# A sum of four scaled groups on GpSimd: a tree of two additions in place of a chain of three

## The diff under test

The three additions of 512 elements for a block (first + second, + third, + fourth group) become two: one of 1024 elements that adds groups three and four onto groups one and two in place, and one of 512 that adds the two results into `part`. The first addition waits for all four scaled groups; before, the first waited for two, the second for three and the third for four. The wait for the `part` buffer moves to the second addition. The folds of the block before keep their places: the first behind addition 0, the second behind addition 1.

```diff
-        ADDS = SCALED - 1
+        ADDS = 2
...
             def add_part(b, sb, n):
 
-                pool.wait_ge(act_scaled, SCALED * b + n + 2)
-                if n > 0:
-                    pool.wait_ge(part_added, ADDS * b + n)
-                elif not is_number(b, 2):
-
-                    pool.wait_ge(vec_added, PAIRS * (SUMMED * (b - 2) + 1))
-                nc.gpsimd.tensor_tensor(part[:, sb], scaled[:, sb, 0] if n == 0 else part[:, sb],
-                                        scaled[:, sb, n + 1], ALU.add).then_inc(part_added, 1)
+                if n == 0:
+                    pool.wait_ge(act_scaled, SCALED * (b + 1))
+                    nc.gpsimd.tensor_tensor(scaled[:, sb, 0:2], scaled[:, sb, 0:2], scaled[:, sb, 2:4],
+                                            ALU.add).then_inc(part_added, 1)
+                else:
+                    pool.wait_ge(part_added, ADDS * b + 1)
+                    if not is_number(b, 2):
+
+                        pool.wait_ge(vec_added, PAIRS * (SUMMED * (b - 2) + 1))
+                    nc.gpsimd.tensor_tensor(part[:, sb], scaled[:, sb, 0], scaled[:, sb, 1],
+                                            ALU.add).then_inc(part_added, 1)
```

## The computation

```python
# e: 512 samples x 32 fields x 32 dims, gathered from 32 tables
for W in (filter_0, filter_1):
    z = jnp.einsum('bhd,bmd->bhmd', x0, prev)      # x0 = e; prev = e, then the first layer's maps
    b, h, m, d = z.shape
    z = z.reshape(b, h * m, d)
    cur = jnp.einsum('bpd,pn->bnd', z, W[0])       # h*m = 32*32, then 32*128; n = 128
    cur = jax.nn.relu(cur)
    prev = cur
    outs.append(cur)
result = jnp.sum(jnp.concatenate(outs, axis=1), axis=-1)
...                                                # then a tower of three dense layers
```

## The kernel as it stood

| what | value |
| --- | --- |
| time, median of 3 runs | 1038.35 us (1034.55 to 1039.46) |
| span of the profiled execution (its own time isn't listed) | 1033.4 us |
| PE busy | 893.4 us, 86% |
| GpSimd (POOL) busy | 842.7 us, 82% |
| VectorE (DVE) busy | 787.4 us, 76% |
| ScalarE (ACT) busy | 642.3 us, 62% |

### Its profile

The page is one execution under the profiler, slowest core; times in us unless marked ns, Lnnn a source line. Parts: engine busy times, 40 slices in busy tenths (PEclk is TensorE's granted clock), DMA queues, the critical chain, the costliest instruction groups (busy, mean ns, idle before and its releaser), DMA issues. The chain is left out here.

```text
span 1033.4 us, 16065 instructions
## 1 busy us (share of the span) xinstructions
PE 893.4 (86%) x3452; PEld 644.8 (62%) x3452; DVE 787.4 (76%) x2259; ACT 642.3 (62%) x2167; POOL 842.7 (82%) x770
## 2 busy tenths in 40 slices
PE   0239999996799999995959999998759999999998
PEld 0116776674577666664747677676547777777773
DVE  3025888885488988894758888896748999999982
ACT  2006777773657767775737777776447777777772
POOL 6736999995779999996859999997458888888891
PEclk9969999998989999998979999999889999999999
DMA  5152212011221112102122111202122111110000
GB/s 134 32 127 92 102 65 62 6 47 40 91 106 65 59 56 59 31 5 81 60 101 74 54 58 58 63 1 76 32 95 85 62 61 61 61 61 1 1 0 1
DMA packets 26514, 59.99 MB, mean 58 GB/s; under 512 B 4568, under 2 KB 11960, under 8 KB 22489
## 3 DMA queue, kind: packets, MB, share of 16 engines
q1 hardware_dynamic: 22361, 57.27, 16.3%
q0 software_dynamic: 4096, 2.11, 1.7%
HBM read 55.17 MB, written 4.20 MB: 57 GB/s over the span
## 5 line engine op out<-in xcount | busy, mean ns | idle before, releaser
L421 ACT ACTIVATE scaled<-act_sums,xs 128x128 f32<-128x128 f32 x2048 | 585.9, 369 | 263.6 <-PE act_sums L697 249.8
L574 DVE SCALAR_TENSOR_TENSOR chain<-vec_sums,xs,chain 128x128 f32<-128x128 f32 x1536 | 420.2, 339 | 0.1
L246 POOL TENSOR_TENSOR part<-part,scaled 128x512 f32<-128x512 f32 x256 | 329.4, 1287 | 9.2 <-ACT scaled L421 7.8
L695 PE MATMUL vec_sums<-w_lo,cur_hi 128*128 128x512 f32 x512 | 242.9, 474 | 5.6 <-DVE chain L574 2.4
L246 POOL TENSOR_TENSOR part<-scaled 128x512 f32<-128x512 f32 x128 | 169.5, 1324 | 73.5 <-ACT scaled L421 49.2
L574 DVE SCALAR_TENSOR_TENSOR chain<-vec_sums,xs,part 128x128 f32<-128x128 f32 x512 | 143.9, 343 | 94.1 <-POOL part L246 69.5
L685 PE MATMUL ps<-z,w 128*128 128x512 f32 x256 | 140.0, 631 | 83.6 <-DVE z L508 83.6
L695 PE MATMUL act_sums<-w_lo,cur_hi 128*128 128x512 f32 x512 | 202.9, 396 | 1.5 <-DVE cur_lo L536 1.5
L696 PE MATMUL vec_sums<-w_hi,cur_hi 128*128 128x512 f32 x512 | 202.3, 395 | 0.0
L697 PE MATMUL vec_sums<-w_hi,cur_lo 128*128 128x512 f32 x512 | 201.6, 394 | 0.0
L697 PE MATMUL act_sums<-w_hi,cur_lo 128*128 128x512 f32 x512 | 201.2, 393 | 0.0
(11 more groups left out here) (71 smaller groups left out, 383.0 us busy)
## 6 DMA issues: line engine op xcount, KB each, us to landing
x_shift<-x_rows SPq DMA_DIRECT2D x31, 1024.0 KB
x_four<-x_rows SPq DMA_DIRECT2D x31, 256.0 KB
x_shift<-x_rows SPq DMA_DIRECT2D x31, 256.0 KB
x_rows<-xt SPq DMA_DIRECT2D x16, 256.0 KB, 2.5
emb<-tbl,ids_sb POOLq DMA_INDIRECT x128, 4.8
w_raw<-w SPq DMA_DIRECT2D x4, 512.0 KB, 6.3
wt<-W_top SPq DMA_DIRECT2D x2, 512.0 KB, 11.7
picks_sb<-picks SPq DMA_DIRECT2D x1, 384.0 KB, 3.8
```

The lines of the kernel that those rows point to most:

```text
L246: nc.gpsimd.tensor_tensor(part[:, sb], scaled[:, sb, 0] if n == 0 else part[:, sb], scaled[:, sb, n + 1], ALU.add).then_inc(part_added, 1)
L421: last = nc.scalar.activation(scaled[:, e % 2, n, i, :], act_sums[:, bank, i * MAPS:(i + 1) * MAPS], ACT.Copy, scale=xs[:, sc, QUAD * n + ...
L574: last = nc.vector.scalar_tensor_tensor(out=chain[:, sb, i, :], in0=vec_sums[:, bank, i * MAPS:(i + 1) * MAPS], scalar=xs[:, sc, QUAD * (S ...
L695: nc.tensor.matmul(bank, hi, w1_lo[:, maps], start=True, stop=False)
```

## Timing with the edit

Slower: a run takes 7.9% more time than it did.

The kernel takes 1121.67 us (median of 4 runs, 1113.32 to 1126.46) where the kernel before took 1037.52 (median of 4). The ratio is 1.0793, with a 95% interval from 1.0739 to 1.0847: 84 us slower. The forecast was 1072 us, in a range up to 1096: the direction was right, the forecast slowdown was less than half of the measured one.

What follows compares the result with a forecast made beforehand. TensorE and GpSimd were taken to bound the loop together. Ten late steps losing 1.8 us and 21 early ones losing 0.9 add 37 us, about 1074; predicted 1072 us, range 1048 to 1096.

Steps and rivals of the forecast that it cites:

- GpSimd saves little work: GpSimd's additions: an addition of 1024 takes 2.34 us, so a block's sum falls only from 3.84 to 3.62 us.
- The path of 7.05 us: From TensorE's end of ScalarE's last quad until TensorE may start its next VectorE block: 7.05 us, before about 6.1.
- the short block: The block of a step without first-layer matmuls: 5.5 us of TensorE work, so a stall of about 1.5 us.
- The sum: Adding up stalls: 1.7 to 2.0 us a step; ten late steps x 1.8 plus 21 early x 0.9 give 37 us.
- the forecast's 1.7 to 2.0: Loss per step in us: about 1.5 from the block without first-layer matmuls, some tenths from its neighbours.
- The early steps: 21 steps with a gather in each block: 0.9 us lost each, as about 1.1 is already lost before the change.
- The opposite outcome that was named: Gather stretch: GpSimd's throughput limits, 0.22 us saved in about 80 blocks returns, wait hidden: about 1020 us; faster 0.08.

## Review

### Why the prediction had the direction right and the size wrong

**The main cause of the outcome.** The change puts both additions, and the fold between them, behind ScalarE's last scaled group; before, only one addition of 512 had to follow it. The time from TensorE's last quad for ScalarE to the finished partial sum was between 3.1 and 5.2 us, by block of the step, and is between 5.8 and 7.2 us now (late steps, those without gathers). VectorE's first quad of each block comes later by that, and TensorE, which was busy 129.03 of 130 us late in the kernel before, waits for VectorE's PSUM banks and is busy 115.81 of 130. Three runs show that the time goes with this path. The old chain of three additions with nothing changed but its first wait, moved to the last group, took 1155.3 us. The tree with the same work but the fold moved ahead of it took 1066.6. The tree with its first addition halved took 1035.9. The kernel before took 1037.5 and the changed one 1121.7. In all three, VectorE's addition into its accumulator is hardly held up by GpSimd any more (0.68 us in 29 to 32 of its 32 times, where the changed kernel has 2.8 us in 14), and the halved tree has a third less to add than the kernel before. So the two fast ones show the shorter path together with fewer meetings of VectorE and GpSimd, and the slow one shows that the loss is there without this meeting.

**GpSimd saves little work.** That little is saved was right, and even that little was overstated: the forecast saved 0.22 us of 3.84 in a block, with 2.34 us for 1024 elements. It takes 2.40 alone and 2.587 in the mean, so all additions together fell from 498.9 to 495.5 us.

**The path of 7.05 us.** The forecast added up undisturbed durations from TensorE's last quad for ScalarE, over the two additions and the fold, to VectorE's first quad. It was right where these durations held: 7.07 us in the mean for blocks of dim 1 (the second of the four in a step), late. TensorE's own work in such a block is 5.45 us, so it should stall for about 1.5 us in front of the next one, and it stalls for 1.64 (7.09 - 5.45).

**The step that failed** was "So the short block leaves a stall of about 1.5 us and its neighbours some tenths: 1.7 to 2.0 us a step". The stall of 1.5 us was there, but it was not nearly all. The late step lost 3.4 us, and a second stall of 1.64 us (by the starts of the matmuls), as long as the first, makes up most of the rest. It lies inside the first block, in front of its third VectorE quad, because VectorE is late from the last block of the step before:

```profile
931.08 2.15 DVE L577 SCALAR_TENSOR_TENSOR chain<-vec_sums,xs,chain 128x128 f32<-128x128 f32 x8
...
932.25 0.50 PE L698 MATMUL vec_sums<-w_lo,cur_hi 128*128 128x512 f32 x1 [1.48 <-DVE chain L577]
```

The sum put this wait at nothing. It used one path length for all four blocks, without what VectorE and GpSimd do to each other. Measured, from TensorE's last quad for ScalarE to the end of VectorE's first quad, blocks of dims 0 to 3 take 7.5, 7.0, 8.5 and 8.4 us late. The kernel before had 4.7, 5.0, 6.4 and 6.8, so its trace showed already that the last two blocks have a longer path than the second. What stretches the path is VectorE's work with two inputs in SBUF, which makes GpSimd's operation wait and is made to wait by it. In the changed kernel's timeline a product of 1.22 us holds the addition of 1024 back, which takes 3.40 us and not 2.40:

```profile
950.04 1.22 DVE L511 TENSOR_TENSOR z<-x_shift,x_four 128x1024 f32<-128x1024 f32 x1
950.12 3.40 POOL L242 TENSOR_TENSOR scaled<-scaled 128x1024 f32<-128x1024 f32 x1 [1.87 <-ACT scaled L424]
...
957.92 2.40 POOL L242 TENSOR_TENSOR scaled<-scaled 128x1024 f32<-128x1024 f32 x1 [1.61 <-ACT scaled L424]
...
958.09 2.78 DVE L555 SCALAR_TENSOR_TENSOR acc<-cur,acc 128x512 f32 x1
```

In the second pair the addition came first, and VectorE's accumulator addition, 0.68 us undisturbed and 1.50 in the late steps of the kernel before, takes 2.78. It stands between VectorE's second and third quad of the last block, and it is what the third VectorE quad of the next block then waits behind. In the one regular late step in which it took 0.68 us, that stall is gone and the step takes 28.8 us, which is still 2.5 more than before. By that one step, this collision is worth about 0.9 us of a late step's 3.4.

**The kernel before had these collisions too, but in slack.** In its timeline the product meets the second fold, which takes 0.46 us alone:

```profile
924.92 2.11 DVE L508 TENSOR_TENSOR z<-x_shift,x_four 128x1536 f32<-128x1536 f32 x1
...
925.38 1.98 POOL L263 TENSOR_TENSOR cur<-fold_sb 128x128 f32<-128x128 f32 x1
```

By the groups of the two pages, the second fold fell from 113.9 to 67.4 us, while the first fold, which now stands behind the last scaled group, rose from 119.7 to 141.8, and the long addition has 24 us more than 128 times its undisturbed 2.40. The held fold delayed the partial sum of the kernel before too (5.2 us in the third block against 3.7 in the second), but TensorE had work of its own for that time: in the whole kernel it waited 2.4 us for VectorE's banks in front of these quads, and 70.4 after the change. GpSimd's later rhythm moved the collisions to where TensorE waits.

With VectorE's two products cut to 16 of 512 columns the tree took 1051.2 us and the chain of three 1003.3: 48 us apart instead of 84. The late steps were 27.5 and 25.6 us there, a loss of 1.9, which is the forecast's 1.7 to 2.0, though spread over two stalls of about 0.5 us and not in one of 1.5. So the size of the forecast fits the late steps of a kernel whose products are cut. The other 36 us of the 84 go to three things that the runs don't part: the time for which the products hold up GpSimd, VectorE's own time in them, and the accumulator addition, which meets nothing any more when the products are cut (0.68 us in every step). In the profiled executions the granted clock fell to 0.50, the lower level of 1.2 GHz, near the end of the tree with the products cut, after TensorE had stood still for more than half of 4 us in front of a first dip; in the chain with the cut it stayed at 1.00. That makes the 48 us larger and the 36 smaller: the 31 steps ahead of this end are 86 us apart with the products and 42 without.

**The early steps** were put at a loss of 0.9 us each. (The sum's own terms, 1.8 lost and 1.1 of it lost already, give 0.7.) The first 20 lost 2.5 each. Six of them start behind a held accumulator addition of 2.8 us, and in these VectorE's product of 1536 elements, 1.76 us undisturbed and about 2.7 at this place before, takes 4.2 to 4.3 us; they last 31.5 to 33.3 us, where the same steps of the kernel before lasted 27.5 to 28.0. No run isolates this. Early, GpSimd was full before the change (116.89 of 120 us), and is busy 104.83 of 120 after it, waiting for ScalarE. The opposite outcome that was named, 1020 us by the work saved, failed on this: GpSimd can't use the time in which it waits for the last group.

The Trainium skill, "SBUF — State Buffer", section "Who interferes with whom", says that a VectorE instruction with two SBUF inputs and a GpSimd instruction that reads SBUF lock each other out, and that the one that came second blocks until the first has finished. The traces agree: 3.40 us for 2.40 in one order, and in the other 2.27 us for an operation of 16 elements that takes 0.16 alone. The section also says that VectorE instructions with at most one SBUF input don't contend, outside the modes that use two ports: the chain's operations, with one large input from PSUM and one from SBUF, kept their 339 to 342 ns in the mean.

### What to carry to other kernels

Fewer and larger operations help an engine that is limited by its work; where the engine feeds a chain of waits, count what stands behind the last input, and start what can be started on the first ones. If a tree is wanted, put unrelated work (here the fold) ahead of it, in the time in which the engine waits anyway: moving the fold gave 55 us back, partly because VectorE's accumulator addition then met nothing. And when an operation moves in time, look at what it will newly meet on the other engines: a sum of undisturbed durations is a lower bound of the path.

### What the runs showed of the hardware that was not expected

- An operation on VectorE that meets GpSimd's pays by GpSimd's length, not by its own: the accumulator addition took 2.78 us with 512 elements and 2.27 with 16, behind an addition of 1024 on GpSimd. Making it smaller is no cure. Another place is: with the fold moved ahead of the tree, the same addition came while GpSimd waited for ScalarE, and took 0.68 us in all steps but one.
- One addition of 1024 elements on GpSimd took 2.40 us undisturbed, two of 512 take 2.56: the larger form saves only 0.16 us, 6%.
- GpSimd's busy share says little of its weight on the time: 813.5 us busy in the kernel of 1121.7 us, 842.7 in that of 1037.5.
